# Graph network with row gathers: row numbers kept in SBUF and copied by VectorE, in place of a load for each batch

**Trace summary.** One profiled execution on the slowest core, in us unless ns is written; L12 is line 12 of the kernel. 1 busy time (PEld: TensorE's weight loads), 2 busy tenths in 40 slices (PEclk: granted clock), 3 DMA queues, 4 the chain that ended last, 5 costly groups with the idle time before them and its releaser, 6 DMA issues.

```text
span 6894.1 us, 120104 instructions
## 1 busy us (share of the span) xinstructions
PE 5056.0 (73%) x24591; PEld 4725.7 (69%) x24591; DVE 4475.5 (65%) x12533; ACT 3481.1 (50%) x7450; POOL 5038.0 (73%) x5211
## 2 busy tenths in 40 slices
PE   7988888888887798888888888764555555555556
PEld 7988887888877788788787877753444444444455
DVE  4766665666666466666666666676677677767777
ACT  4655555555555665555555555562333333333337
POOL 6777777777775877777777777657777777777773
PEclk6555555555555655555555555577888888888888
DMA  7333333333332433333333333265565566566564
GB/s 207 91 85 85 91 87 85 85 88 89 86 85 56 129 93 84 90 87 85 85 85 89 87 85 85 68 184 144 166 180 163 162 175 173 161 174 174 161 180 139
DMA packets 719314, 810.99 MB, mean 118 GB/s; under 512 B 170825, under 2 KB 532627, under 8 KB 718467
## 3 DMA queue, kind: packets, MB, share of 16 engines
q1 hardware_dynamic: 558482, 468.06, 23.5%
q0 software_dynamic: 159968, 334.75, 20.8%
q10 hardware_dynamic: 144, 0.14, 0.0%
HBM read 753.61 MB, written 48.89 MB: 116 GB/s over the span
## 4 chain that ended last, share of the span: by engine, by line
PE 23%; POOL 12%; DVE 11%; issue 10%; DMA 7%; DVEq 2%; ACT 1%; SPq 1%; POOLq 0%; ACTq 0%
POOL G L790 12%; PE bA L905 8%; PE bS L967 8%; DVE acc L1576 4%; DMA st<-d_neg 3%; DVE bA L1843 2%; PE bM L967 2%; PE bE L967 2%; DMA G<-table,idx 2%; DMA G<-ztable,idx 2%; DVE ch L1849 2%; PE bA L811 1%; DVEq L1546 1%; DVEq L1425 1%; DVE S L1584 1%
## 5 line engine op out<-in xcount | busy, mean ns | idle before, releaser
L790 POOL DMA_INDIRECT G<-table,idx x3322 | 3222.3, 970 | 1033.9 <-issue 920.0
L967 PE MATMUL bS<-G,S 128*128 x8816 | 2011.9, 388 | 301.2 <-DVE acc L1576 164.6
L967 PEld LDWEIGHTS bS<-G,S 128*128 128x128 f32 x8816 | 1734.7, 278 | 411.4 <-DVE acc L1576 239.1
L790 POOL DMA_INDIRECT G<-ztable,idx x1661 | 1583.6, 953 | 524.0 <-issue 461.2
L905 PEld LDWEIGHTS bA<-adst,st 128*128 128x128 f32 x7872 | 1794.4, 332 | 186.6 <-issue 176.9
L905 PE MATMUL bA<-adst,st 128*128 x7872 | 1711.2, 342 | 113.9 <-issue 99.3
L1576 DVE TENSOR_TENSOR acc<-acc,bS 128x136 f32 (+1 forms) x4408 | 1276.5, 290 | 233.6 <-PE bS L967 65.8
L1212 ACT ACTIVATE st<-xd,neg_p 128x512 f32<-128x512 bf16 x972 | 695.9, 716 | 1087.3 <-PE bA L905 1063.5
L1231 ACT ACTIVATE S<-iota_row,nd 128x128 f32<-128x128 f32 x3352 | 1058.8, 387 | 46.3 <-issue 30.0
L811 PE MATMUL bA<-ident,G 128*128 128x128 f32 x1664 | 313.0, 326 | 800.2 <-DVE ch L1849 690.1
L811 PEld LDWEIGHTS bA<-ident,G 128*128 128x128 f32 x1664 | 230.2, 168 | 868.8 <-DVE ch L1849 747.6
(11 more groups left out here) (219 smaller groups left out, 4319.3 us busy)
## 6 DMA issues: line engine op xcount, KB each, us to landing
xd<-d_drel SPq DMA_DIRECT2D x328, 384.0 KB
xd<-in_ew SPq DMA_DIRECT2D x312, 256.0 KB
st<-d_neg SPq DMA_DIRECT2D x312, 256.0 KB
G<-table,idx POOLq DMA_INDIRECT x3322
isend<-in_ew SPq DMA_DIRECT2D x104, 256.0 KB
isend<-d_neg SPq DMA_DIRECT2D x104, 256.0 KB
G<-ztable,idx POOLq DMA_INDIRECT x1661, 2.5
table<-G SPq DMA_DIRECT2D x48, 264.0 KB, 4.1
```

What stands on the lines that cost most here:

```text
L790: pool.indirect_dma_start(G[:, r, c, 0:width], None, from_table, bass.IndirectOffsetOnAxis(ap=idx[:, r, c:c + 1], axis=0)).then_inc(gather ...
L967: mm = pe.matmul(bank_of(l, u, r, k)[:, j * w:(j + 1) * w], S[:, onehots(r, i), s, :], chunk_at[0][s], start=True, stop=True)
```

**Timings so far.**

| | before |
|---|---|
| time, median of 3 | 6897.67 us (6896.87 to 6898.04) |
| the profiled execution's own time | 6896.13 us |
| its span in the profile | 6894.1 us |
| TensorE busy | 5056.0 us (73%) |
| GpSimd busy | 5038.0 us (73%) |
| VectorE busy | 4475.5 us (65%) |
| ScalarE busy | 3481.1 us (50%) |
| VectorE's wait for `st<-d_neg` before L1843 | 387.8 us, in 49 waits |
| VectorE's wait for the gathered rows before L1617 | 558.3 us, in 94 waits |

**Computes.**

```python
def gat_conv(x, edge_index, W, att_src, att_dst, bias):
    h = (x @ W).reshape(N, HEADS, HEAD_DIM)
    e = leaky(a_src[src] + a_dst[dst])
    ex = jnp.exp(e - segment_max(e, dst)[dst])
    alpha = ex / (segment_sum(ex, dst)[dst] + 1e-16)
    return segment_sum(h[src] * alpha[:, :, None], dst).reshape(N, HIDDEN) + bias
...
x = _layernorm(x + relu(gat2(relu(gat1(x)))))
msgs = z[edge_dst] @ Wd + z[edge_src] @ Ws + edge_weight[:, None] * ww + bm
agg = segment_max(msgs, edge_dst)
out = _layernorm(z + relu(z @ W1a + agg @ W1b + b1) @ W2 + b2)
```

**Change tried.** The whole list of row numbers (128 x 1664 int32) is loaded once, in the setup of the first layer, into `idx_all`. For each batch VectorE copies 32 of its columns into the ring `idx`; SyncE's load remains only for the first five batches of each layer. In the first two layers the copy stands just before the logits of a batch, in the third at the end of a batch's last step, behind waits for the batch's four pieces.

```diff
+        idx_all = sb("idx_all", [P, NCH], I32)
...
+        idx_kept = block_in[7]
...
             def idx_load(l, b, r, it):
                 done = rows_landed(l, None, r, it - 1)
-                if l == 2 and (not isinstance(b, int) or b >= RING):
-                    for m in range(4):
-                        sp.wait_ge(pieces[r][m], piece_landed(None, r, it - 1, m))
-                        sp.nop(nofuse=True)
-                elif due(done):
+                if due(done):
                     sp.wait_ge(gathered[r], done)
                     sp.nop(nofuse=True)
-                sp.dma_start(idx[:, r, :], d_idx[b]).then_inc(idx_in[r], 16)
+                sp.dma_start(idx[:, r, :], d_idx[:, b * CB:(b + 1) * CB]).then_inc(idx_in[r], 16)
...
             def late_inputs():
                 sp.dma_start(c_rest[:, :], rest).then_inc(in_rest, 16)
+                for n in range(XR):
+                    sp.wait_ge(xin_in[n], x_groups(n))
+                sp.dma_start(idx_all[:, :], d_idx).then_inc(idx_kept, 16)
...
# in the loop of the first two layers, and in that of the third:
-                    if not isinstance(b, int) or b + RING < NB:
-                        idx_load(l, b + RING, r, it + 1)
...
+            def next_rows(b, r):
+                if not isinstance(b, int) or b + RING < NB:
+                    vec.tensor_copy(idx[:, r, :], idx_all[:, bass.ds((b + RING) * CB, CB)]).then_inc(idx_in[r], 16)
...
                 def logits(b, r, it):
                     done = quad(l, b + 4, 0) if not isinstance(b, int) or b + 4 < UNITS else (l + 1) * NQ
                     dve.wait_ge(gathered[r], rows_landed(l, b, r, it))
+                    next_rows(b, r)
                     dve.wait_ge(ex_done, done)
...
+                if l == 0:
+                    dve.wait_ge(idx_kept, x_groups(7) + 16)
...
# third layer, after the eight steps of a batch:
+                    for m in range(4):
+                        dve.wait_ge(pieces[r][m], piece_landed(b, r, it, m))
+                        dve.nop(nofuse=True)
+                    next_rows(b, r)
                     edge_quad(l, b, r, it, 5)
...
-        "idx": padded(src, E_PAD, 0).reshape(NB, CB, P).transpose(0, 2, 1),
+        "idx": padded(src, E_PAD, 0).reshape(NCH, P).T,
```

**After the run.** Change in run time: +0.21%.

The changed kernel takes 6911.91 us (median of 29 runs, 6904.9 to 6922.2) against 6897.25 us (median of 29 runs, 6893.5 to 6901.0): 14.7 us more, a ratio of 1.0021 with a 95% interval of 1.0015 to 1.0027. The profiled execution took 6910.41 us, its span is 6908.6 us, 14.5 us more than before's.

The account below looks back on a forecast made before the run. GpSimd's issuing of gathers was taken as the bound. Removed loads and off-path copies counted for little; sets newly lying over gathers' starts were to add about 8 us, giving 6905 us, range 6875 to 6950.

Parts of the forecast that it names:

- Its chances were split at 0.2%: Whole kernel's time: faster by over 0.2% had chance 0.15, within 0.2% 0.43, slower by over 0.2% 0.42.
- GpSimd bounds the kernel: All layers: GpSimd's issuing of gathers sets the pace, 1.273 and 1.252 us apart in layers one and three, undisturbed 1.247.
- the removed loads are worth nothing: SyncE's row-number loads: the change removes 141 loads that GpSimd never waits for.
- freeing SyncE in the third layer: Third layer: VectorE's 388 us of waiting for masks mostly goes; direct gain at most the gathers' stretch, 8 us.
- The copies were put at 0.15 us each: VectorE: 141 small copies of about 0.15 us each, 21 us in all, off GpSimd's path.
- the sets over the gathers' starts: Shifted VectorE sets stretch more gathers: 34 us if the third layer reaches 0.8 us a batch; about 8 us expected.
- The strongest way to the other side: First two layers: new offsets make sets miss gathers' starts, saving half of 104 x 0.8 us, 42 us; hence 6856 us.

**Why the prediction was right, and which term was too small.**

The prediction was 6905 us, 8 us slower, with 6875 to 6950 as its range; the kernel takes 6911.9 us, 14.7 us slower (ratio 1.0021, 1.0015 to 1.0027). Its chances were split at 0.2%, and the interval lies on both sides of that, so the run doesn't say which of them came true.

The main cause of the outcome: GpSimd issues the gathers one behind another, one in 1.25 us, and sets the pace of all three layers, and the change moves VectorE's one-hot sets (the instructions that write `S`) more over the starts of gathers. A gather that starts while a set is running ends 0.82 us after the set's end, in place of 0.94 us after its own start. Over the kernel the sets cost 102.3 us of such stretch instead of 90.2, in one trace of each. With each set made by four short instructions, the kernel with the change took 6824.7 us and the one without 6828.3 us: the 14.7 us are gone, and no direct cost of the copies or of the list is seen.

Point by point:

- That GpSimd bounds the kernel and that the removed loads are worth nothing was right. GpSimd's idle time between the third layer's gathers is 523.5 us after and 524.0 us before.
- That freeing SyncE in the third layer would mostly end VectorE's wait for the masks (388 us) and give little, 8 us at most, was right: it gave nothing. TensorE's wait for gathered rows there rose from 90 to 713 us in its place: every engine but GpSimd has slack, and the slack only changes its owner.
- The copies were put at 0.15 us each, off the path. They take 0.181 us, 25.5 us in all, off the path. Their cost is indirect: in the first layer the logits of a batch start 0.31 us after a gather's start in the median (1494.91 to 1495.22 us in one batch) where before they start 0.16 us after one (1491.04 to 1491.23 us), and the sets behind them move too.
- The term that was mis-sized is the sets over the gathers' starts, put at "a fraction" of 34 us, about 8 us, with the third layer in mind. The third layer alone gave 7.7 us (6.4 to 14.1). That it came so near the 8 us is luck, since no row was given for the size of the fraction. The first two layers, to which the sum gave nothing, added 3.5 and 0.9 us. Of the four sets behind a batch's logits, the first ends 0.46 and 0.47 us behind a gather's start in place of 0.28 and 0.35 us, so it stretches by more (16.0 to 25.7 us over both layers); the second went from 32.8 to 37.1 us, the third moved clear of any start (5.1 us to 0), and the fourth went from 29.5 to 24.8 us. The setup added 1.1 us where VectorE's instructions on one tensor lay over 11 starts instead of 4. Together 13.2 us; the remainder of the 14.5 us of the span is in the gaps between the first layer's gathers (1 us) and between and behind the layers.
- The strongest way to the other side, that new places would clear the first two layers' starts, did happen to one set in four, the third behind the logits. The first outweighed it.

What moves the sets in the third layer is the freed SyncE and not the copy there. With the third layer's loads merely put one batch later in SyncE's order, and no copy in the kernel, 15.2 us were lost there and the kernel took 6904.9 against 6893.2 us (10 of these 11.7 us go with undisturbed gathers that started 1250.4 ns apart in place of 1248.4, so here it is the 15.2 us that show it and not the time). With all copies in place and SyncE's wait put back, 7.4 us were lost and it took 6901.3 against 6898.4 us. With copies in the first two layers only, 6.7 us were lost there, and the kernel took 6902.2 against 6898.4 us.

What stays open: the times don't add up as the traces do. The parts, timed alone, came out at +2.4 us (copies in the third layer only) and +3.8 us (first two only), less than 14.7 us together, though each has an interval of about 7 us to either side. With copies in the third layer only, the second layer lost 37 us where the kernel before's trace shows 46, though VectorE does there what it does in the kernel before; that kernel ran on a chip on which the kernel before takes 4 us less. The kernel with the later loads ran on that chip too, has the kernel before's code in the first two layers, and lost 41 us in the second and 34 in the first (38 in before's trace). So a loss of this kind moves by 4 us and more in a layer where the copies play no part; whether by chip or by execution was not tried.

**What to carry to other kernels.**

Where GpSimd issues gathers back to back and sets the pace, as it does here, ask of a change not only what it adds to the path but which VectorE instructions it moves over the gathers' starts; an idle time that is taken away elsewhere can buy nothing and move them to a worse place, as VectorE's 388 us did here. Measure the stretch first (mean against median of a gather: 972 and 944 ns) and take it away at its source: splitting VectorE's two-tensor sets into short one-tensor instructions took 65 us off the kernel before (6893.2 to 6828.3 us), over four times what the change under study cost. The 0.2% of this change said nothing of its idea until that term was out.

**What the runs showed of the hardware that was not expected.**

Which VectorE instructions hold a gather back is sharply divided. Of the instructions of the changed kernel that ran both 0.06 and 0.15 us after a gather's start (stretched: by over 20 ns):

```
one-hot sets, two tensors in SBUF (L1581)                 351 gathers, 321 stretched, mean 0.29 us
setup, one bf16 tensor in SBUF to fp32 (L1516)             11 gathers,  11 stretched, mean 0.13 us
scans with three small inputs in SBUF (L1635)              40 gathers,   4 stretched, mean 0.004 us
transposes of 32 columns in SBUF (L1630)                   37 gathers,   0 stretched
sums to acc with one input in PSUM (L1573)                886 gathers,   0 stretched
values with weights in PSUM (L1664)                       271 gathers,   0 stretched
scans of the third layer, one input in PSUM (L1853)       400 gathers,   0 stretched
```

So the instructions with an input in PSUM did no harm, however long, and the sets and those of L1516, with all tensors in SBUF, cost the gather their remaining time; the short scans and transposes, in SBUF as well, cost next to nothing. The 30 sets that stretched nothing are those that began less than 0.037 us before the gather's start, or after it. The Trainium skill's page "SBUF — State Buffer", section "SBUF: two separate sides", says that VectorE and GpSimd share one pair of SBUF ports under an exclusive lock, taken by VectorE's two-port modes and, against a GpSimd instruction that reads SBUF, by instructions with two SBUF inputs; the counts for the sets and for the inputs in PSUM agree with it.

The page also says that whichever starts first holds the pair for its whole instruction and the other fully blocks. That is borne out for VectorE in front. With GpSimd in front it is so for a part of the gather only, and which part depends on the form of VectorE's instruction. In the changed kernel every set that starts from 0.036 us before to 0.040 us after a gather's start ends 0.72 us after that start, the longest taking 0.76 us, and the gather keeps its 0.94 us; one that starts 0.08 to 0.94 us into a gather takes its usual 0.68 us (0.694 us at most). A copy or a short set, with one tensor, is held in just that later part:

```profile
5729.28 0.94 POOL L787 DMA_INDIRECT G<-ztable,idx  x1 [0.30 <-issue]
5729.79 0.43 DVE L1597 COPY idx<-idx_all 128x32 int32 x1 [0.22 <-issue]
```

This copy started 0.52 us into a gather and took 0.43 us for 0.18. The changed kernel has five like it, which start 0.52 to 0.74 us into a gather and all end 0.95 us after its start. The short one-tensor instructions of the sets that start 0.48 to 0.72 us into a gather take 0.34 to 0.48 us in the median, for 0.28, and those that start 0.08 to 0.44 us in take 0.28 us.

The places are sensitive beyond what was expected: a copy of 0.18 us, at the end of a wait of 6 us, moves the logits by 0.14 us in the median, and with them 3.5 us of loss in one layer. The changed kernel also varies more from run to run, over 17 us against 7.5 us before.
